# Second mixer: the lower half of a state addition moved from VectorE to GpSimd

## What was changed

GpSimd gets two more additions in each step, one for each batch: it adds the lower eight rows of the update with b to the lower eight rows of S, behind its additions of v times k. VectorE adds the upper eight rows alone. VectorE's product with b becomes two instructions for each batch, the lower half first, and GpSimd waits for that half. The next step's product with a waits for both engines' additions.

```diff
--- before.py
+++ after.py
@@ -2355,6 +2355,7 @@
         a_s, sa_mm, u_s, c_s, d_s = (sems("ws_" + n) for n in ("prod_a", "sa_mm", "update_b", "state_b", "state"))
         q_s, y_mm, y_s = (sems("ws_" + n) for n in ("prod_q", "y_mm", "y"))
         v_mm, vk_s = sems("ws_v_mm"), sems("ws_update_v")
+        um_s, e_s = sems("ws_update_b_lower"), sems("ws_state_lower")
         two = lambda t: t.rearrange("p (b n) -> p b n", b=B)
         v4, k4, a4, b4 = (two(t[:, 0:B * T]) for t in (vT, fK, fA, fB))
         at = lambda t: slice(CB * t, CB * (t + 1))
@@ -2377,6 +2378,9 @@
                             pool.wait_ge(q_s, 2 * (s - 1) + b + 1)
                         pool.wait_ge(a_s, 2 * s + b + 1)
                         pool.tensor_tensor(S[:, b, 0:RS], S[:, b, 0:RS], vk[:, :, b], ALU.add).then_inc(d_s, 1)
+                    for b in range(B):
+                        pool.wait_ge(um_s, 2 * s + b + 1)
+                        pool.tensor_tensor(S[:, b, RS:2 * RS], S[:, b, RS:2 * RS], ub[b][:, RS:2 * RS], ALU.add).then_inc(e_s, 1)
 
             @block.tensor
             def _(pe):
@@ -2436,7 +2440,7 @@
                 for s in range(CS):
                     for b in range(B):
                         if s:
-                            dve.wait_ge(c_s, 2 * (s - 1) + b + 1)
+                            dve.wait_ge(c_s, 2 * (s - 1) + b + 1); dve.wait_ge(e_s, 2 * (s - 1) + b + 1)
                         dve.tensor_tensor(pa[b][:], S[:, b], rows(a4, b, 2 * RS, s), ALU.mult).then_inc(a_s, 1)
                     if s:
                         prod_q(s - 1)
@@ -2447,11 +2451,12 @@
                         dve.tensor_tensor(vk[:, 4 * i:4 * i + 4], ps_v[i][:], k4[:, :, at(s)].unsqueeze(1).to_broadcast([P, 4, B, CB]), ALU.mult).then_inc(vk_s, 1)
                     for b in range(B):
                         dve.wait_ge(sa_mm, 2 * s + b + 1)
-                        dve.tensor_tensor(ub[b][:], ps_sa[b][:], rows(b4, b, 2 * RS, s), ALU.mult).then_inc(u_s, 1)
+                        dve.tensor_tensor(ub[b][:, RS:2 * RS], ps_sa[b][:, RS:2 * RS], rows(b4, b, RS, s), ALU.mult).then_inc(um_s, 1)
+                        dve.tensor_tensor(ub[b][:, 0:RS], ps_sa[b][:, 0:RS], rows(b4, b, RS, s), ALU.mult).then_inc(u_s, 1)
                     for b in range(B):
                         dve.wait_ge(u_s, 2 * s + b + 1); dve.wait_ge(d_s, 2 * s + b + 1)
-                        dve.tensor_tensor(S[:, b], S[:, b], ub[b][:], ALU.add).then_inc(c_s, 1)
-                dve.wait_ge(c_s, 2 * CS)
+                        dve.tensor_tensor(S[:, b, 0:RS], S[:, b, 0:RS], ub[b][:, 0:RS], ALU.add).then_inc(c_s, 1)
+                dve.wait_ge(c_s, 2 * CS); dve.wait_ge(e_s, 2 * CS)
                 prod_q(CS - 1)
                 for b in range(B):
                     dve.wait_ge(ends, b + 1)
```

## What the kernel has to compute

```python
def step(s, inp):
    q_, w_, k_, v_, a_, b_ = inp
    sa = jnp.einsum('bhij,bhj->bhi', s, a_)
    s = s * w_[:, :, None, :] + sa[..., None] * b_[:, :, None, :] + v_[..., None] * k_[:, :, None, :]
    return (s, jnp.einsum('bhij,bhj->bhi', s, q_))
_, y = jax.lax.scan(step, s0, (qt, wt, kt, vt, at, bt))
```

## Where the time went without the edit

| what | value |
|---|---|
| median of 3 runs | 5029.27 us (5024.13 to 5065.81) |
| the profiled execution | 5039.06 us, span 5037.3 us |
| VectorE busy in the span | 3616.5 us (72%) |
| GpSimd busy in the span | 2356.4 us (47%) |
| TensorE matmuls busy in the span | 4361.1 us (87%) |
| first product with a to last state addition of the 32 steps | begins at 3617.7, last addition at 3953.3 us |

### One profiled run, no edit

The page is one execution under the profiler, slowest core; times in us unless marked ns, Lnnn a source line. Parts: engine busy times, 40 slices in busy tenths (PEclk is TensorE's granted clock), DMA queues, the critical chain, the costliest instruction groups (busy, mean ns, idle before and its releaser), DMA issues. The chain is left out here.

```text
span 5037.3 us, 119247 instructions
## 1 busy us (share of the span) xinstructions
PE 4361.1 (87%) x44750; PEld 2934.2 (58%) x44750; DVE 3616.5 (72%) x8352; ACT 2854.5 (57%) x6836; POOL 2356.4 (47%) x1900
## 2 busy tenths in 40 slices
PE   4898989999999989898899899955588879998998
PEld 2666666666666666666666466531266656655665
DVE  5676767777677767775787588556799668857874
ACT  2565666666556656564687388435200138846872
POOL 2455444555445545553675277234322247725751
PEclk7899999999899999998999899977799789989998
DMA  2000000000000000001000000000000010000000
GB/s 91 7 10 10 8 9 10 10 9 9 8 10 10 9 9 10 10 8 33 8 0 26 5 0 0 1 7 0 9 1 1 1 33 0 0 27 5 0 0 17
DMA packets 170138, 53.47 MB, mean 11 GB/s; under 512 B 142304, under 2 KB 166112, under 8 KB 168928
## 3 DMA queue, kind: packets, MB, share of 16 engines
q1 hardware_dynamic: 168160, 44.24, 4.0%
q10 hardware_dynamic: 1536, 3.21, 0.2%
HBM read 36.92 MB, written 10.49 MB: 9 GB/s over the span
## 5 line engine op out<-in xcount | busy, mean ns | idle before, releaser
L440 PE MATMUL gd_ps<-gd_taps,gd_xwins 128*128 128x512 f32 x1024 | 552.5, 655 | 10.6 <-DVE gd_delta L985 10.6
L1124 POOL TENSOR_TENSOR gd_gV<-gd_g,cst 128x512 f32<-128x512 f32 x128 | 130.5, 1043 | 621.9 <-ACT gd_X L786 621.9
L1686 ACT ACTIVATE L_ffn_s<-L_ffn_s,L_ffn_nb,L_ffn_r 128x128 f32<-128x128 f32 x1024 | 419.4, 482 | 3.2
L917 DVE SCALAR_TENSOR_TENSOR gd_qkT<-gd_ps,gd_w_qk,gd_qkT 128x256 f32<-128x256 f32 x768 | 364.2, 481 | 69.0 <-ACT gd_qkT L721 48.5
L1506 POOL TENSOR_TENSOR L_ffn_t<-L_ffn_t 128x512 f32<-128x512 f32 x128 | 190.2, 1486 | 392.6 <-DVE L_ffn_t L1727 392.6
L440 PEld LDWEIGHTS gd_ps<-gd_taps,gd_xwins 128*128 128x128 f32 x1024 | 189.6, 203 | 141.4 <-issue 106.7
L417 PE MATMUL gd_ps<-x0T,gd_w_qk 128*128 (+1 forms) x512 | 178.0, 444 | 93.4 <-DVE gd_ab L881 46.7
L1725 DVE TENSOR_TENSOR L_ffn_t<-L_ffn_ps,L_ffn_sb_rope 128x512 f32<-128x512 f32 x256 | 176.7, 690 | 101.0 <-PE L_ffn_ps L1531 101.0
L1130 POOL TENSOR_TENSOR gd_decay<-gd_decay,cst 128x512 f32<-128x512 f32 x128 | 171.2, 1360 | 153.9 <-ACT gd_decay L757 153.9
L1175 POOL TENSOR_TENSOR gd_gate<-gd_gate,gd_o 128x512 f32<-128x512 f32 x128 | 159.4, 1279 | 137.8 <-DVE gd_o L1020 137.8
L1508 POOL TENSOR_TENSOR L_ffn_r<-L_ffn_ss,L_ffn_mhalf 128x8 f32<-128x8 f32 x128 | 211.0, 1648 | 10.4 <-DVE L_ffn_ss L1749 5.2
(11 more groups left out here) (408 smaller groups left out, 13166.5 us busy)
## 6 DMA issues: line engine op xcount, KB each, us to landing
L_ffn_sb_rope<-in_rope SPq DMA_DIRECT2D x4, 2048.0 KB, 8.4
gd_tap_row<-in_L_attn_conv_v SPq DMA_DIRECT2D x2, 2048.0 KB, 15.6
gd_blocks<-gd_nA SPq DMA_DIRECT2D x256, 16.0 KB, 1.7
gd_Z<-gd_blocks SPq DMA_DIRECT2D x32, 128.0 KB, 2.0
gd_inverses<-gd_Z SPq DMA_DIRECT2D x32, 128.0 KB, 1.7
gd_gV<-gd_inverses SPq DMA_DIRECT2D x256, 16.0 KB, 1.9
L_ffn_sb_wqkv<-in_L_ffn_wqkv SPq DMA_DIRECT2D x4, 768.0 KB, 8.9
out<-out_tok SPq DMA_DIRECT2D x8, 256.0 KB, 2.6
```

Of the source, the lines that this page charges most:

```text
L440: ins = pe.matmul(ps[at][:], xwin(j)[:, t:t + P], taps[:, t, 512 * i:512 * (i + 1)], start=(t == 0), stop=(t == TAPS - 1))
L917: ins = dve.scalar_tensor_tensor(produced(j, i), ps[6 + i % 2][:, P + t:P + t + WIDE], w_tap[:, at, t:t + 1], produced(j, i), ALU.mult, AL ...
L1686: ins = act.activation(s[b][:, i, k], s[b][:, i, k], ACT.Exp, scale=r[b][:, h:h + 1], bias=nb[b][:, i, k:k + 1])
```

## On the chip

Run time went up by 0.71%.

| | median | runs |
|---|---|---|
| before | 5035.37 us (5010.79 to 5068.67) | 13 |
| changed | 5064.66 us (5039.76 to 5097.14) | 13 |

The ratio is 1.0071, with a 95% interval of 1.0045 to 1.0098: some 36 us more (23 to 49), within 1%; the two medians lie 29 us apart, inside that interval. The direction forecast was right. The 5076 us of the forecast stood against a kernel before of 5029 us, a ratio of 1.0093.

The account below looks back on a forecast made before the run. VectorE was taken as the only limit, busy for all 10.55 us of a step. The serial chain ended at 3789.74 instead of 3788.26, 1.48 us more a step, 47 us over 32 steps: 5029 + 47 = 5076 us, range 5040 to 5093.

Parts of the forecast that it names:

- the two engines exclude each other: VectorE's additions and products with a, both inputs in SBUF, wait while GpSimd runs: 1.48 us more a step.
- the new wait: The next product with a waits for GpSimd's new additions; the experiments' rival put the loss there.
- The sign of it: Kernel before: the first addition took 1.48 us, 0.27 above its sisters, ending 1.08 us behind GpSimd's end.
- the serial chain behind GpSimd's last addition of v times k: Nothing overlaps behind 3783.55: upper additions 1.21, GpSimd additions 2.56, products with a 2.42 us, ending at 3789.74.
- the side of before: The same stretch in the kernel before: 1.48 + 3 x 1.21 us behind 3783.15, ending at 3788.26.
- The split of the product with b: On VectorE, two instructions for one cost up to 0.29 us a step; 512 columns take 676 ns, 1024 take 1207.
- Free overlap of the engines: Strongest way to not slower: second product with a ends at 3787.32, 0.9 us earlier a step, about 5000 us.
- A shared rate: In-between case: the engines share a rate instead of a lock, costing about half, near 5050 us.

## Looking back

### Why the prediction was right

**The main cause, that the two engines exclude each other, was right.** The prediction was 5076 us, because VectorE's instructions with both inputs in SBUF would wait while GpSimd adds; 5064.66 us were measured. VectorE's additions and products with a take both inputs from SBUF, and none of them makes headway while GpSimd adds. In the changed kernel each that is held up ends a fixed time behind GpSimd's end: 0.55 us for 512 columns, 1.08 for 1024. With GpSimd's additions on other tiles and the next product with a not waiting for them, a step still took 11.61 us against 10.55 before, so the new wait has no part in the loss. With fills of 1.06 us in their place, which read nothing, it took 9.51. The exclusion therefore accounts for the whole loss: the two GpSimd additions of a step add 1.13 and 1.12 us to the chain and take 1.18 off VectorE's part of it, which went from 4.49 to 3.31 us behind GpSimd's last addition of v times k; that leaves 1.07. That it is GpSimd's reading which excludes is the likeliest account; a fill differs from an addition in more than that.

**The sign of it could be read before.** One addition of the old kernel took 1.48 us where the others took 1.21, and it ended 1.08 us behind GpSimd's end, with an overlap of 0.40 us. With VectorE's product with b split and nothing else changed, the overlap was 0.27 us and the addition took 1.35, again ending 1.08 behind GpSimd. One such row in a kernel whose engines overlap briefly gives away what a longer overlap will cost.

**The size was too large by two fifths.** The prediction had 1.48 us more a step; it was 1.07 (11.62 against 10.55), over 32 steps 34 us instead of 47, and 33.4 us measured in the stage. The term that was mis-sized is the serial chain behind GpSimd's last addition of v times k, counted with recorded durations of instructions that nothing holds up: two half additions of VectorE 1.21 (half of two whole ones), two of GpSimd 2.56, two products with a 2.42, together 6.19 us. It measured 0.55 + 1.13 + 0.55 + 1.12 + 1.08 + 1.13 = 5.56 us. An instruction that is held up takes less from the other engine's end than it takes alone (0.55 against 0.68 us, 1.13 against 1.28, 1.08 against 1.21); that a part of it goes by before the hold is a reading of these numbers and not shown by itself. And one that follows another on the same engine starts some 0.08 us before that one's recorded end. The 1.08 stood in the very row from which the exclusion was read, but the sum went by 1.21. The same slip on the side of before was smaller, 5.11 counted and 4.89 measured (from 3783.15 to 3788.04), so 0.63 - 0.22 = 0.41 us too much were left. The rows of the kernel before for it:

```profile
3783.15 2.62 DVE L2453 TENSOR_TENSOR wkv_S<-wkv_S,ws_ub 128x1024 f32<-128x1024 f32 x2
...
3785.69 2.35 DVE L2440 TENSOR_TENSOR ws_pa<-wkv_S,x0T 128x1024 f32<-128x1024 f32 x2
```

**The split of the product with b belonged at nothing in the sum.** The prediction put it at up to 0.29 us a step and then left it out without giving a reason, so that it came out right was in part luck. It costs VectorE 0.13 us a step by spacing, but the addition behind it is held up by GpSimd anyway. With the split alone a step stayed at 10.55 us.

**The rivals.** Free overlap of the engines, with about 5000 us, would have needed a step near 9.6 us; it took 11.62. The products with b, which take one input from PSUM, do run freely beside GpSimd's additions of v times k (halves of 512 columns begin 0.60 us apart there), so the idea holds for them; the change put GpSimd's new work beside instructions for which it doesn't. A shared rate would have let a longer overlap leave less to do behind it. Instead VectorE's two additions of a step each ended 0.55 us behind GpSimd, one after an overlap of 0.27 us and the other after 1.20: each stood still and then worked at full speed.

**The whole time.** 5064.66 us against 5035.37 us, ratio 1.0071 (1.0045 to 1.0098): 23 to 49 us, which holds the stage's 33.4. Single executions differ by as much as that in stretches that no kernel here changed (3601.9 to 3635.5 us ahead of the steps, in six profiles), so one pair of totals would have said little.

**What stays open.** With the fills, the stage gained 31 us, and the whole kernel 16 us (1 to 32) by the ratio of its runs. In its one profile the following stage ran at a granted clock of 0.53, against 0.63 to 0.73 in the five kernels whose steps take 10.55 to 11.62 us. Whether TensorE's denser work in shorter steps (93% busy against 84%) brings that lower clock, or it was chance, isn't settled by one profile. What the measured outcome of the change is made of doesn't hang on it.

### What to carry to other kernels

Before moving work from a full VectorE to GpSimd, look at where the inputs of the instructions beside it lie: in this kernel only those with an input in PSUM ran on freely beside GpSimd's additions. Where the engines exclude each other and VectorE is full, a move pays only if GpSimd does the columns faster than VectorE; here 512 columns cost 1.13 us on GpSimd and saved 0.59 on VectorE, so moving 512 columns a batch made the step 1.07 us longer, and moving 256, the smallest share tried, 0.52. And when engines exclude each other, the profile shows no idle time: look for durations above the shape's usual, and take ends from ends.

### What the runs showed that was not expected

- GpSimd is held up as VectorE is: its additions of 512 columns had a recorded duration of 1.70 us in the mean, with 1.13 us behind VectorE's end. With nothing in the way two of its additions follow each other 1.23 us apart. Of the 3.4 us recorded for the two new ones in a step, 2.25 are work and the rest is standing still.
- The engines alternated strictly, one instruction each, in every step but the first. VectorE's second addition had been ready since 3794.88, but GpSimd's, begun at 3794.36 behind the first, went ahead of it and ended at 3796.08.
- TensorE's granted clock was lower in the changed kernel's steps, 0.93 in the mean of the stage against 0.99 before, with its matmuls busy for 82% of the stage against 84%. It cost nothing there: VectorE and GpSimd set the length of a step, and a step was 11.62 us long both where its clock stood at 1.00 (from 3784.93 us on) and, as the mean of two steps, early in the stage (3633.81 to 3657.06 us), where the mean clock was 0.93.
